# Two attention blocks on one core: scores of two head pairs issued together, other PSUM pairs, V's bias on VectorE

## The edit

The pairs of PSUM banks for scores, maxima, contexts and V move to other places, so that the third group's scores take the pair that the projections of Q and K used. The shifted scores of all four heads of a group become one call, and ScalarE waits once for a group. Maxima are turned at other points and VectorE takes the third group's first maxima ahead of the second group's shift. V's product is made in two parts between other work, and VectorE adds its bias out of PSUM, where ScalarE copied and GpSimd added. In attention 1, the projections' order of Q and K changes, and two of the fillers (12 and 6 matmuls) are left out.

```diff
-        MAX_SLOT = ((0, 1), (2, 0), (0, 1))
-        EXP_SLOT = ((1, 2), (2, 0), (1, 2))
-
-
-        QK_ORDER = (((0, 0), (0, 1), (1, 0), (1, 1), (2, 0), (2, 1)), ((0, 1), (0, 0), (1, 1), (1, 0), (2, 1), (2, 0)))
+        MAX_SLOT = ((0, 1), (2, 0), (0, 3))
+        EXP_SLOT = ((1, 2), (2, 0), (2, 3))
+
+
+        QK_ORDER = (((0, 0), (0, 1), (1, 0), (1, 1), (2, 0), (2, 1)), ((0, 1), (0, 0), (1, 0), (1, 1), (2, 0), (2, 1)))
...
         def qk_bank(l, n):
-            return banks[:, 6 + n % 2, 0:TILE if l == 1 and n % 2 else TOKENS]
-
-        TURNED = (2, 6, 3)
-
-        def turned(l, g):
-
-            return banks[:, TURNED[g], 0:queries_of(l)]
+            return banks[:, 6 + n % 2, 0:TILE if l == 1 and QK_ORDER[1][n][1] == 0 else TOKENS]
+
+        def turned(l):
+
+            return banks[:, 2, 0:queries_of(l)]
 
         def context_bank(l, g, tile):
 
             if l == 0:
-                return banks[:, 6 + g, TILE * tile:TILE * (tile + 1)] if g < 2 else banks[:, tile, 0:TILE]
-            return banks[:, (6, 7, 7)[g], (0, 0, TILE)[g]:(TILE, TILE, 2 * TILE)[g]]
+                return banks[:, 2 + g, TILE * tile:TILE * (tile + 1)] if g < 2 else banks[:, tile, 0:TILE]
+            return banks[:, (2, 3, 3)[g], (0, 0, TILE)[g]:(TILE, TILE, 2 * TILE)[g]]
 
         def h_psum(c):
 
             return banks[0:HALF, 6 + c, 0:TOKENS]
 
-        v_psum = by_tiles(banks[:, 7, :])
+        v_psum = by_tiles(banks[:, 3, :])
...
-                    def values():
-
-                        pe.wait_ge(qk_copied[l], 2 * QUADS)
-                        for tl in range(TILES):
-                            mm = halves(v_psum[:, tl, :], lambda c: hT[:, c, TILE * tl:TILE * (tl + 1)],
-                                        lambda c: w_qkv[l][:, c, 2 * QUADS * 128:])
-                        mm.then_inc(v_done[l], 1)
-
-                    def scores(g, pairs, slots, queries_first):
+                    def values(tl):
+
+                        mm = halves(v_psum[:, tl, :], lambda c: hT[:, c, TILE * tl:TILE * (tl + 1)],
+                                    lambda c: w_qkv[l][:, c, 2 * QUADS * 128:])
+                        if tl == TILES - 1:
+                            mm.then_inc(v_done[l], 1)
+
+                    def scores(g, slots, queries_first):
 
                         for kt, qt, at, cut in MAX_BLOCKS[l]:
                             of_q, of_k = slice(TILE * qt, TILE * (qt + 1)), slice(TILE * kt, TILE * (kt + 1))
-                            for j in [2 * pair + i for pair in pairs for i in range(2)]:
+                            for j in range(QUAD):
                                 rows = slice(SLOT * j, SLOT * (j + 1))
                                 q, k = qT[rows, g, of_q], kT[rows, g, of_k]
                                 mm = nc.tensor.matmul(banks[:, 2 * slots[j // 2] + j % 2, at:at + TILE],
@@ -693,18 +689,18 @@
                     def max_scores(g):
 
                         pe.wait_ge(qk_copied[l], 2 * g + 2)
-                        scores(g, (0, 1), MAX_SLOT[g], True).then_inc(s_done[l], 1)
-
-                    def exp_scores(g, pairs):
+                        scores(g, MAX_SLOT[g], True).then_inc(s_done[l], 1)
+
+                    def exp_scores(g):
 
                         pe.wait_ge(q_shifted[l], g + 1)
-                        scores(g, pairs, EXP_SLOT[g], False).then_inc(st_done[l], 1)
+                        scores(g, EXP_SLOT[g], False).then_inc(st_done[l], 1)
...
                         project(4)
                         pe.wait_ge(top_done[0], 1)
                         hide_pair(0, maskq)
+                        turn_maxima(0)
                         max_scores(1)
-                        turn_maxima(0)
                         project(5)
                         hide(3, maskk)
                         pe.wait_ge(q_shifted[0], 1)
                         hide(2, maskk)
-                        exp_scores(0, (0,))
                         pe.wait_ge(top_done[0], 3)
                         hide_pair(2, maskk)
-                        exp_scores(0, (1,))
-                        pe.wait_ge(p_done[0], 1)
-                        hide_pair(1, maskq)
-                        pe.wait_ge(qk_copied[0], 5)
-                        turn_maxima(1)
+                        exp_scores(0)
+                        pe.wait_ge(qk_copied[0], 6)
+                        hide_pair(3, maskq)
+                        pe.wait_ge(top_done[0], 4)
                         hide_pair(0, maskq)
                         max_scores(2)
+                        pe.wait_ge(p_done[0], 1)
+                        turn_maxima(1)
                         pe.wait_ge(p_done[0], 2)
                         hide_pair(2, maskk)
-                        exp_scores(1, (0,))
-                        values()
+                        values(0)
                         pe.wait_ge(top_done[0], 5)
                         hide_pair(0, maskk)
-                        exp_scores(1, (1,))
+                        exp_scores(1)
+                        turn_maxima(2)
+                        values(1)
+                        hide_pair(3, maskk)
                         pe.wait_ge(p_done[0], 3)
                         hide_pair(2, maskk)
-                        turn_maxima(2)
-                        hide(2, maskk)
-                        pe.wait_ge(q_shifted[0], 3)
-                        hide(3, maskk)
-                        exp_scores(2, (0, 1))
+                        exp_scores(2)
                         pe.wait_ge(v_copied[0], 1)
-                        pe.wait_ge(q_shifted[0], 2)
                         context(0, 0)
                         context(0, 1)
...
                     else:
-                        keep_busy(12, banks[:, 3, 0:TILE])
                         pe.wait_ge(hT_done[1], 2)
                         project(0)
                         pe.wait_ge(own_T_done, 2)
@@ -797,29 +789,25 @@
                         project(2)
                         max_scores(0)
                         project(3)
-                        pe.wait_ge(top_done[1], 1)
+                        project(4)
+                        turn_maxima(0)
                         max_scores(1)
-                        turn_maxima(0)
-                        project(4)
                         project(5)
-                        exp_scores(0, (0,))
                         pe.wait_ge(top_done[1], 3)
-                        exp_scores(0, (1,))
-                        pe.wait_ge(qk_copied[1], 5)
+                        exp_scores(0)
+                        pe.wait_ge(top_done[1], 4)
+                        max_scores(2)
+                        pe.wait_ge(p_done[1], 1)
                         turn_maxima(1)
-                        pe.wait_ge(p_done[1], 1)
-                        max_scores(2)
+                        values(0)
                         pe.wait_ge(p_done[1], 2)
-                        exp_scores(1, (0,))
-                        values()
                         pe.wait_ge(top_done[1], 5)
-                        exp_scores(1, (1,))
+                        exp_scores(1)
+                        turn_maxima(2)
+                        values(1)
                         pe.wait_ge(p_done[1], 3)
-                        turn_maxima(2)
-                        keep_busy(6, banks[:, 2, 0:TILE])
-                        exp_scores(2, (0, 1))
+                        exp_scores(2)
                         pe.wait_ge(v_copied[1], 1)
-                        pe.wait_ge(q_shifted[1], 2)
                         context(0, 0)
                         pe.wait_ge(p_done[1], 4)
                         context(1, 0)
...
-                    def maxima(g):
+                    def maxima(g, pair):
 
                         if g == 0:
                             dve.wait_ge(top_set, 1)
                         if g >= 2:
                             dve.wait_ge(top_turned[l], g - 1)
                         dve.wait_ge(s_done[l], g + 1)
-                        for pair in range(2):
-                            at = SUM_ROW + 2 * SLOT * pair
-                            for i, cols in enumerate((slice(0, TILE), slice(TILE, JOB)) if l == 0
-                                                     else (slice(0, TOKENS),)):
-                                ins = nc.vector.tensor_reduce(top[:, g % 2, i, at:at + SLOT + 1:SLOT],
-                                                              pair_banks(MAX_SLOT[g][pair])[:, :, cols],
-                                                              AX.X, ALU.max, negate=True)
-                            ins.then_inc(top_done[l], 1)
+                        at = SUM_ROW + 2 * SLOT * pair
+                        for i, cols in enumerate((slice(0, TILE), slice(TILE, JOB)) if l == 0
+                                                 else (slice(0, TOKENS),)):
+                            ins = nc.vector.tensor_reduce(top[:, g % 2, i, at:at + SLOT + 1:SLOT],
```

(92 more changed lines are left out.)

## The program it belongs to

```python
x = x + conv_block(_gn(x))          # group norm, 3x3 conv, selective scan in 4 directions, gate, projection
t = _to_tokens(x)                   # 256 tokens of width 192 per image
t = t + _L1_attn_ref(_ln_t(t))      # causal attention, 12 heads of 16
t = t + _L1_ffn_ref(_ln_t(t))       # full attention, 12 heads of 16, then an MLP and 4 experts

# causal attention
qkv = (x @ W_attn + b_attn).reshape(b, s, 3, H, HS)
scores = jnp.einsum('bqhd,bkhd->bhqk', q, k) / scale
scores = jnp.where(causal, scores, -jnp.inf)
attn = jax.nn.softmax(scores, axis=-1)
out = jnp.einsum('bhqk,bkhd->bqhd', attn, v).reshape(b, s, H * HS)
return out @ W_proj + b_proj

# attention of the feed-forward layer (then MLP and experts)
h = _ln(x, ln1_g, ln1_b)
qkv = h @ in_w.T + in_b
...
scores = jnp.einsum('bqhd,bkhd->bhqk', q, k) / jnp.sqrt(jnp.float32(D))
attn = jax.nn.softmax(scores, axis=-1)
ctx = jnp.einsum('bhqk,bkhd->bqhd', attn, v).reshape(B, N, E)
x = x + ctx @ out_w.T + out_b
```

## Where the time went without the edit

| | us |
|---|---|
| time, median of 3 runs (lowest, highest) | 158.89 (158.72, 159.13) |
| the profiled execution's own time | 158.98 |
| its span on the slowest core | 157.2 |
| PE busy in the span | 141.9 (90%) |
| stretch 77.83 to 101.55 (attention 0): length, PE, DVE, ACT, POOL busy | 23.72: 22.33, 12.16, 8.10, 1.15 |
| stretch 106.78 to 125.40 (attention 1): length, PE, DVE, ACT, POOL busy | 18.62: 17.15, 7.67, 7.60, 5.10 |

### Its profile

One profiled execution on the slowest core, in us unless ns is written; L12 is line 12 of the kernel. 1 busy time (PEld: TensorE's weight loads), 2 busy tenths in 40 slices (PEclk: granted clock), 3 DMA queues, 4 the chain that ended last, 5 costly groups with the idle time before them and its releaser, 6 DMA issues.

```text
span 157.2 us, 3651 instructions; the slowest of 8 cores (155.9 to 157.2 us)
## 1 busy us (share of the span) xinstructions
PE 141.9 (90%) x1548; PEld 121.4 (77%) x1548; DVE 92.4 (59%) x202; ACT 60.7 (39%) x138; POOL 51.7 (33%) x55
## 2 busy tenths in 40 slices
PE   7899999798877887899999998899899898999993
PEld 7878689676655665788778877897777798999992
DVE  3548699999999999845245426871743505041111
ACT  3039667663355546001233343014247140362240
POOL 0340906677776677810600020059102103000000
PEclk9999999999999999999999999999999999999999
DMA  6899998999800000000000000000000000000000
GB/s 117 195 239 255 242 298 188 235 211 328 361 5 0 0 0 4 0 4 0 2 4 0 4 0 4 0 2 0 4 0 4 0 0 4 0 0 4 0 0 25
DMA packets 1986, 10.77 MB, mean 69 GB/s; under 512 B 353, under 2 KB 838, under 8 KB 1746
## 3 DMA queue, kind: packets, MB, share of 16 engines
q1 hardware_dynamic: 1970, 10.54, 26.1%
HBM read 10.45 MB, written 0.10 MB: 67 GB/s over the span
## 4 chain that ended last, share of the span: by engine, by line
PE 44%; DVE 7%; issue 5%; ACT 1%; POOL 1%; POOLq 0%; DVEq 0%
PE banks L454 15%; PE banks L686 7%; PE banks L449 6%; PE banks L873 5%; PE banks L724 2%; PE banks L629 2%; PE banks L716 2%; DVE states L1059 1%; PE banks L648 1%; DVE sp_three L1146 1%; PE banks L707 1%; DVE y_s L1143 1%; DVE y_s L1141 1%; PE banks L601 1%; PE banks L656 1%
## 5 line engine op out<-in xcount | busy, mean ns | idle before, releaser
L449 PE MATMUL banks<-warm 128*128 128x128 bf16 x438 | 31.3, 233 | 1.3 <-DVE warm L926 1.0
L449 PEld LDWEIGHTS banks<-warm 128*128 128x128 bf16 x438 | 28.8, 106 | 3.4 <-issue 1.0
L1479 POOL TENSOR_TENSOR states<-states,C_rows 128x1024 f32<-128x1024 f32 x11 | 26.2, 2383 | 11.7 <-DVE states L1059 10.2
L1059 DVE TENSOR_TENSOR_SCAN states<-sp_three,banks 128x512 f32<-128x512 f32 x24 | 27.9, 1203 | 0.3 <-ACT sp_three L1330 0.3
L532 PEld LDWEIGHTS banks<-parts,slot_store 128*128 128x128 f32 x192 | 23.8, 190 | 5.4 <-issue 5.3
L532 PE MATMUL banks<-parts,slot_store 128*128 128x256 f32 x192 | 26.4, 289 | 1.1 <-ACT sp_three L1330 0.8
L1330 ACT ACTIVATE sp_three<-banks,a_neg 128x255 f32<-128x255 f32 x48 | 18.8, 474 | 17.0 <-PE banks L532 17.0
L1124 DVE TENSOR_REDUCE slot_store<-banks 128x2 fp32r<-128x512 f32 (+1 forms) x18 | 9.7, 596 | 9.8 <-PE banks L686 9.8
L1052 DVE TENSOR_TENSOR banks<-banks,B_rows 128x512 f32<-128x512 f32 x24 | 15.3, 687 | 0.0
L454 PE MATMUL banks<-fT,w_up 96*128 96x128 f32 x120 | 14.5, 277 | 0.0
L454 PEld LDWEIGHTS banks<-fT,w_up 96*128 96x128 f32 x120 | 13.8, 192 | 0.3
(11 more groups left out here) (199 smaller groups left out, 195.3 us busy)
## 6 DMA issues: line engine op xcount, KB each, us to landing
w_up<-w_up_dram SPq DMA_DIRECT2D x1, 2880.0 KB, 29.8
w_dn<-w_dn_dram SPq DMA_DIRECT2D x1, 2880.0 KB, 35.8
w_qkv<-w_qkv_dram SPq DMA_DIRECT2D x2, 720.0 KB, 15.3
rows_of<-rows_of_dram SPq DMA_DIRECT2D x1, 770.0 KB, 11.3
w_o<-w_o_dram SPq DMA_DIRECT2D x2, 288.0 KB, 15.6
consts<-consts_dram SPq DMA_DIRECT2D x1, 474.0 KB, 7.3
second<-second_dram SPq DMA_DIRECT2D x1, 459.0 KB, 5.9
xT<-xT_dram SPq DMA_DIRECT2D x1, 192.0 KB, 2.9
```

The source lines that it names most:

```text
L449: nc.tensor.matmul(where, warm[:, :], warm[:, :], start=True, stop=True, skip_group_check=True)
L1059: nc.vector.tensor_tensor_scan(state[g % HELD][:, order], decays[g % 2][:, order], now[:, order], 0.0, ALU.mult, ALU.add).then_inc(scan_do ...
L1479: nc.gpsimd.tensor_tensor(now[:, :], now[:, :], C_rows[:, :], ALU.mult).then_inc(cmul_done, 1)
```

## Forecast, written ahead of the run

TensorE's own time in its written order was taken to bound both attentions. Savings of 2.2 + 2.9 - 0.7 = 4.4 us gave about 154.5 from 158.89 us, rounded up for new waits to 154.6 us, range 153.6 to 156.0.

## Timing with the edit

The edit saved 2.4% of the run time.

The changed kernel takes 155.06 us (median of 4 runs, 154.98 to 155.19) where the kernel before took 158.84 us beside it: 3.78 us less, a ratio of 0.9757 with a 95% interval of 0.9739 to 0.9776. The granted TensorE clock is 1.00 on all eight cores of the profiled execution.

What follows compares the result with a forecast made beforehand.

Steps and rivals of the forecast that it cites:

- Attention 0, 2.2 us forecast: Attention 0: two shifted-score calls less, 1.74 us, plus the vanished 0.43 us wait for the third group's shift; together 2.2 us.
- The price of a call: Both attentions: a shifted-score call costs its length whatever its heads; two calls less save 1.74 and 1.28 us.
- The fillers, 1.02 us forecast: Attention 1: the fillers of 12 and 6 matmuls lie on the chain; leaving them out saves 0.67 + 0.35 us.
- The exponentials' wait of 0.61 us forecast to go: Attention 1: this wait goes, since the third group's scores get a free pair of banks; saves 0.61 us.
- The 0.7 us given back for V's bias on VectorE: Attention 1: VectorE's bias addition just ahead of the first context costs 0.7 us; in attention 0 it hides.
- 2.2 us were forecast: Attention 1: 2.9 us saved by calls, fillers and the exponentials' wait, less 0.7 us for V's bias.
- ScalarE's and GpSimd's work on V, called off the path: Both attentions: the copy and addition these engines lose were off the path, so no saving was counted.
- The way to slower, a clock that falls without the fillers: Attention 1: TensorE idles, its clock halves, about 9 us of work doubles, time about 163 us; slower given 0.04.

## Afterwards

### Why the prediction was right

**The main cause of the 3.78 us.** In attention 0 TensorE's own time was cut, and no wait took its place. A shifted-score call of two heads takes as long as one of four (0.87 and 0.88 us) when a matmul over all rows follows it, since two heads fill only half of the row slots. The merged calls cut TensorE's busy time in attention 0 from 19.74 to 18.09 us, and the idle time went from 0.39 us to none: 2.04 us. With two-head calls and mask writes between them put back into the changed kernel's attention 0, that stretch took 20.15 us (20.13 before) and the kernel 156.78 us. The merge is not enough: put alone into the kernel before it gave the same busy time, 18.09 us, but 2.57 us of idle time, and 159.78 us, slower than before. The gain is from the merge and the new banks and order together. Attention 1 gave 1.98 us, from 17.25 to 15.27. With its two fillers put back it took 15.95 us, so 0.68 us is theirs; the other 1.30 us is 0.55 us less busy time (16.24 to 15.69 us) and 0.75 us less idle time (1.01 to 0.26 us), from calls, banks and order together, which no run took apart there. The two gains add up to 4.02 us; in the profiled executions the changed kernel came to attention 0 0.23 us later (at 75.71 against 75.48 us).

The Trainium skill, "TensorEngine Tiling (Array Packing)", section "Key Properties", says that different tiles of the array can load weights and multiply in parallel. The traces agree: 24 instructions on four row slots took 0.88 us, 12 on two took 0.87 us.

**Attention 0, 2.2 us forecast (two calls less, and the wait for the third group's shift gone).** Right: 2.04 us, 1.65 of busy and 0.39 of idle time. V's second half and the mask writes now stand between the turn and the third group's scores, and TensorE has no idle time in the stretch.

**The price of a call.** The prediction priced every removed call at its own length: 2 x 0.87 us in attention 0, 2 x 0.64 us in attention 1. In attention 1 this was mis-sized. There the two calls of group 0 stood next to each other before, and already ran beside each other, both in 0.84 us where one call of four heads takes 0.73; only group 1's were apart, with V's product between. Three rows of the kernel before (timeline: start us, us, operation; in brackets TensorE's idle time ahead of it, and what ended it):

```profile
111.24 0.73 PE L686 MATMUL banks<-kT,C_rows 32*128 32x128 f32 x16 [0.55 <-ACT C_rows L1366]
...
113.56 0.84 PE L686 MATMUL banks<-C_rows,kT 32*128 32x128 f32 x16
...
114.97 0.73 PE L686 MATMUL banks<-kT,C_rows 32*128 32x128 f32 x16 [0.32 <-ACT states L1374]
```

Of the 1.32 us of busy time that attention 1 lost, 0.77 us came back with the two fillers, which leaves 0.55 us for the calls and the new order, in place of 1.28; merged calls alone, put into the kernel before, cut 0.49 us there. Splitting the calls again without anything between them cost 0.60 us in attention 0 (18.69 against 18.09 us), 0.30 us a group, and nothing in attention 1. So 1.44 of attention 0's 2.04 us need no merged call, only calls that stand next to each other.

**The fillers, 1.02 us forecast.** On the chain, but worth less: put back, they made attention 1 0.68 us longer.

**The exponentials' wait of 0.61 us forecast to go.** It went, but TensorE had idled for only 0.32 us of it (last row above), as it turned maxima beside it. Other waits came: the chain now crosses VectorE's maxima and shift from 112.27 to 113.39 us. All in all idle time in attention 1 fell by 0.66 us, from 1.01 to 0.35.

**The 0.7 us given back for V's bias on VectorE.** Too dear: the addition took 0.57 us, and 0.45 us of it ran beside the third group's scores, which end 0.16 us ahead of the first context (115.01 + 0.66 = 115.67 against 115.83 us, with the scores' length from the chain of the run with fillers). In attention 0 it was hidden, as forecast. The prediction also left out a wait: before, TensorE idled 0.55 us for ScalarE's copy of Q (first row above), and in the changed kernel, with the keys and queries projected in another order, that wait does not come; no run tested this order alone. So in attention 1 three terms were too large (the calls by 0.7 us, the fillers and the exponentials' wait by 0.3 each), and against them stand V's bias, too dear by 0.5, and the 0.55 us that were not counted. That 2.2 us were forecast and 1.98 found is in good part luck.

**ScalarE's and GpSimd's work on V, called off the path.** True of the order before; in the new order, V back on these engines cost 1.42 us (156.48 against 155.06 us).

**The way to slower, a clock that falls without the fillers.** It did not come: the granted clock is 1.00 in both attentions of the changed kernel, whose TensorE idles for 0.35 us in attention 1. Its price, 9 us of TensorE's work at half speed, is shown by no run; TensorE was busy for 14.92 us in that attention.

### What to carry to other kernels

Price a matmul on part of the rows by what stands next to it: calls on other rows beside it ran along for 0.3 us or nothing here, while four matmuls over all rows between them made each pay its full length. Before merging two calls, look at which banks the work behind them writes: the merged call finishes as one, so its first half is no longer read while the second half is computed, and where the next work writes into these banks the saving becomes a wait. And where an engine's work was off the path, ask again after each reordering, since making V later put the copy and the addition on it.

### What the runs showed of the hardware

Two calls of two heads each, next to each other, cost nothing in attention 1 but 0.32 us a group in attention 0 (1.20 against 0.88 us). The calls differ in their blocks, three against two, and by what follows; no run here tells which of these counts.

In the profiled execution of the kernel before with merged calls alone, one core of eight lost half of its clock just when the contexts began. Its stretches (length, busy time of each engine with instructions, granted clock of TensorE, DMA):

```profile
core 3: us, PE busy (x) PEld busy (x) DVE busy (x) ACT busy (x) POOL busy (x), PEclk, DMA share, GB/s
84.90:95.00 10.10, 7.82 (x144) 6.56 (x148) 3.70 (x8) 3.55 (x7) 1.00 (x1) 1.00 0.01 2
...
95.00:97.00 2.00, 2.00 (x44) 2.00 (x40) 0.66 (x2) 1.49 (x2) 0.00 (x0) 0.50 0.00 0
...
98.50:99.00 0.50, 0.50 (x15) 0.39 (x8) 0.44 (x2) 0.00 (x0) 0.00 (x0) 1.00 0.00 0
```

TensorE had been busy for 7.82 of the 10.10 us ahead of that, with two waits of 0.93 us and one of 0.39; at 0.50 (1.2 of 2.4 GHz) the chain needed 1.38 us from the first context matmul to the first transpose on VectorE (94.91 to 96.29 us), where a core with clock 1.00 needed 0.86 us (94.66 to 95.52 us). The other seven cores ran the same program with clock 1.00 in this stretch. This core's mean clock over the whole execution, 0.989, recurs on changing cores: in four of this kernel's seven executions one or two cores had it (core 3, core 7, cores 1 and 3, core 7), while in the ten of the kernel before beside them none was under 0.998. The kernel's loss does not hang on it: on a core that kept 1.00 the two attentions were 0.53 and 0.44 us longer than before. Why it was these cores stays open. The Trainium skill, "TensorE: Matmul & The Clock Gate", section "What's actually happening", names two states of TensorE's clock gate, half of the pulses and all of them. The 0.50 and 1.00 of these stretches agree.
